# Attention rounds reordered to pairs, V, pairs, side steps, with late reading of projections

### What does this kernel compute?

```python
# attention 0 (rope): cam keeps the first 51 and the last 256 of 512 keys
Q = Q * cos + _rotate_half(Q) * sin
K = K * cos + _rotate_half(K) * sin
scores = jnp.where(cam, einsum('bhqd,bhkd->bhqk', Q, K) / np.sqrt(hd), neg)
probs = jax.nn.softmax(scores, axis=-1)
...  # one key's value is added to later values by a Bernoulli gate
out = einsum('bhqk,bhkd->bhqd', probs, V) ... @ wo.T
x = _layernorm(x + out)
x = _layernorm(x + moe(x))
# attention 1: q, k, v with biases, softmax over all 512 keys
x = _layernorm(x + attn1(x))
x = _layernorm(x + ffn(x))
```

### What does the change do?

In each round the side steps had three places: behind the first pair, behind the second, behind the last. Now there are two: `side[0]` with the V matmuls in the middle, and `side[1]` at the end of the round. The tables of side steps are rewritten, so that some steps move by one or two rounds. In the plain layer `chunk(1, 0)` moves ahead of the rounds. VectorE and ScalarE no longer follow the list itself but `lagged(plan)`: a run of `chunk`, `turn` and `value` steps is taken behind the next max unit, unless another side step comes first. TensorE, GpSimd and the DMA queue keep the list. The matmuls and their operands are the same.

```diff
--- before.py
+++ after.py
@@ -46,6 +46,7 @@
 SCORE_N, MAX_N = 2, 3
 HSLOTS = 4
 CSLOTS = 4
+LATE = ("chunk", "turn", "value")
 MOE_ORDER = [(0, 0), (0, 1), (0, 2), (1, 0), (0, 3), (1, 1), (1, 2), (1, 3)] + \
     [(n, blk) for n in range(2, GROUPS) for blk in range(B)]
 
@@ -81,18 +82,19 @@
         plan += maxima(0, 8) + guards(1) + maxima(8, 16) + chunks(1, 0) + maxima(16, 32) + [("shift", 0, 0)] + chunks(1, 1) + [("stack", 1, 0)]
         plan += maxima(32, lead)
         slots = [
-            lambda b: ([], [("guard", b + 2, 0)], []),
-            lambda b: ([("heads", b - 1, 3)], [("guarded", b + 2, 0)], [("guard", b + 2, 1)]),
-            lambda b: ([("out", b - 1, 0)], [("guarded", b + 2, 1)], [("chunk", b + 1, 2)]),
-            lambda b: ([("shift", b, 1)], [("turn", b + 1, 2)], [("proj", b - 1, 0)]),
-            lambda b: ([("heads", b, 0)], [("clamp", b + 1, 2)], [("mend", b - 1, 0), ("proj", b - 1, 1)]),
-            lambda b: ([("chunk", b + 1, 3)], [("turn", b + 1, 3)], [("mend", b - 1, 1)]),
-            lambda b: ([("clamp", b + 1, 3), ("stack", b + 1, 1)], [("norm", b - 1, 0)], [("pick", b + 1, 0)]),
-            lambda b: ([("heads", b, 1)], [("gate", b + 1, 0), ("norm", b - 1, 1)], [("gate_v", b + 1, 0)]),
-            lambda b: ([("gate_p", b + 1, 0)], [("gate_m", b + 1, 0)], [("chunk", b + 2, 0)]),
-            lambda b: ([("turn", b + 2, 0)], [("shift", b + 1, 0)], [("clamp", b + 2, 0)]),
-            lambda b: ([("heads", b, 2)], [("chunk", b + 2, 1)], [("turn", b + 2, 1)]),
-            lambda b: ([("clamp", b + 2, 1), ("stack", b + 2, 0)], [("value", b + 1, 0)], [("value", b + 1, 1)]),
+            lambda b: ([], [("chunk", b + 1, 2)]),
+            lambda b: ([("heads", b - 1, 3)], [("turn", b + 1, 2)]),
+            lambda b: ([("out", b - 1, 0), ("clamp", b + 1, 2)], [("chunk", b + 1, 3)]),
+            lambda b: ([("shift", b, 1)], [("turn", b + 1, 3)]),
+            lambda b: ([("clamp", b + 1, 3), ("stack", b + 1, 1), ("heads", b, 0)], [("proj", b - 1, 0), ("guard", b + 2, 0)]),
+            lambda b: ([("guarded", b + 2, 0), ("guard", b + 2, 1), ("pick", b + 1, 0)],
+                       [("mend", b - 1, 0), ("proj", b - 1, 1), ("guarded", b + 2, 1)]),
+            lambda b: ([("mend", b - 1, 1)], [("gate", b + 1, 0)]),
+            lambda b: ([("heads", b, 1), ("norm", b - 1, 0), ("gate_v", b + 1, 0)], [("chunk", b + 2, 0)]),
+            lambda b: ([("gate_p", b + 1, 0), ("gate_m", b + 1, 0), ("norm", b - 1, 1)], [("turn", b + 2, 0)]),
+            lambda b: ([("clamp", b + 2, 0), ("shift", b + 1, 0)], [("chunk", b + 2, 1)]),
+            lambda b: ([("heads", b, 2)], [("turn", b + 2, 1)]),
+            lambda b: ([("clamp", b + 2, 1), ("stack", b + 2, 0), ("value", b + 1, 0)], [("value", b + 1, 1)]),
         ]
 
         ahead = {0: [("fetch", 0, 0)], 3: [("split", 0, 0), ("split", 0, 1)], 4: [("logits", 0, 0), ("split", 1, 0)],
@@ -103,24 +105,24 @@
     else:
         plan += [("xt", 0, 0), ("xt", 0, 1)] + chunks(0, 0, 1) + [("stack", 0, 0)]
         plan += chunks(0, 2, 3) + [("stack", 0, 1), ("value", 0, 0), ("value", 0, 1), ("xt", 1, 0), ("xt", 1, 1)]
-        plan += maxima(0, 32) + [("shift", 0, 0)] + maxima(32, lead)
+        plan += maxima(0, 12) + chunks(1, 0) + maxima(12, 32) + [("shift", 0, 0)] + maxima(32, lead)
         slots = [
-            lambda b: ([("chunk", b + 1, 0)], [], []),
-            lambda b: ([("heads", b - 1, 3)], [], [("chunk", b + 1, 1)]),
-            lambda b: ([("out", b - 1, 0), ("stack", b + 1, 0)], [], []),
-            lambda b: ([("proj", b - 1, 0)], [], []),
-            lambda b: ([("proj", b - 1, 1)], [], [("chunk", b + 1, 2)]),
-            lambda b: ([("heads", b, 0)], [], [("norm", b - 1, 0)]),
-            lambda b: ([("shift", b, 1)], [], [("norm", b - 1, 1)]),
-            lambda b: ([("chunk", b + 1, 3)], [], []),
-            lambda b: ([("value", b + 1, 0), ("stack", b + 1, 1)], [], []),
-            lambda b: ([("heads", b, 1)], [], []),
-            lambda b: ([("value", b + 1, 1)], [], []),
-            lambda b: ([("xt", b + 2, 0)], [], []),
-            lambda b: ([("xt", b + 2, 1)], [], []),
-            lambda b: ([("heads", b, 2)], [], []),
-            lambda b: ([("shift", b + 1, 0)], [], []),
-            lambda b: ([], [], []),
+            lambda b: ([], [("chunk", b + 1, 1), ("stack", b + 1, 0)]),
+            lambda b: ([], [("heads", b - 1, 3)]),
+            lambda b: ([], [("out", b - 1, 0)]),
+            lambda b: ([], [("proj", b - 1, 0)]),
+            lambda b: ([], [("proj", b - 1, 1)]),
+            lambda b: ([("norm", b - 1, 0)], [("heads", b, 0)]),
+            lambda b: ([("norm", b - 1, 1)], [("shift", b, 1)]),
+            lambda b: ([], [("chunk", b + 1, 2)]),
+            lambda b: ([], [("chunk", b + 1, 3), ("stack", b + 1, 1)]),
+            lambda b: ([], [("heads", b, 1)]),
+            lambda b: ([], [("value", b + 1, 0)]),
+            lambda b: ([], [("xt", b + 2, 0), ("xt", b + 2, 1)]),
+            lambda b: ([], [("value", b + 1, 1)]),
+            lambda b: ([], [("heads", b, 2)]),
+            lambda b: ([], [("shift", b + 1, 0)]),
+            lambda b: ([], [("chunk", b + 2, 0)]),
         ]
 
         ahead = {r: [("convert", r - 6, 0)] for r in range(6, 6 + F_CH)}
@@ -131,11 +133,11 @@
         for r in range(rounds):
             side = [[step for step in part if 0 <= step[1] < B and step not in taken] for part in slots[r](b)]
             if b == B - 1:
-                side[2] += ahead.get(r, [])
+                side[1] += ahead.get(r, [])
             units = maxima(64 * b + lead + 2 * (32 * r // rounds), 64 * b + lead + 2 * (32 * (r + 1) // rounds))
             before = [("pv", (b * rounds + r - 1) // rounds, (r - 1) % rounds)] if b or r else []
-            plan += [("score", b, 4 * r)] + units[0:1] + side[0] + [("score", b, 4 * r + 1)] + units[1:2] + side[1]
-            plan += [("score", b, 4 * r + 2)] + units[2:3] + before + [("score", b, 4 * r + 3)] + units[3:4] + side[2] + units[4:]
+            plan += [("score", b, 4 * r)] + units[0:1] + [("score", b, 4 * r + 1)] + units[1:2] + side[0] + before
+            plan += [("score", b, 4 * r + 2)] + units[2:3] + [("score", b, 4 * r + 3)] + units[3:4] + units[4:] + side[1]
     plan += [("pv", B - 1, rounds - 1)] + after[0] + [("heads", B - 1, 3)] + after[1] + [("out", B - 1, 0)] + after[2]
     for i in range(2):
         plan += [("proj", B - 1, i)] + [("mend", B - 1, i)] * rope
@@ -145,6 +147,23 @@
 def group_end(n):
 
     return G_CH * (max(k for k, (g, _) in enumerate(MOE_ORDER) if g == n) + 1)
+
+
+def lagged(plan):
+
+
+    scores = [i for i, step in enumerate(plan) if step[0] == "score"]
+    out, held = plan[:scores[0]], []
+    for step in plan[scores[0]:]:
+        if step[0] in LATE:
+            held.append(step)
+            continue
+        if step[0] not in ("score", "max", "pv"):
+            out, held = out + held, []
+        out.append(step)
+        if step[0] == "max":
+            out, held = out + held, []
+    return out + held
 
 
 def max_unit(n):
@@ -326,6 +345,7 @@
             L = Phase()
             L.n, L.rope, L.per_quad, L.rounds = n, r, per_quad, 4 * per_quad
             L.plan = attention_plan(per_quad, r)
+            L.late = lagged(L.plan)
             L.use = misc_uses(L.plan)
             L.misc_ready = sem(f"l{n}_misc_ready")
             L.max_ready = sem(f"l{n}_max_ready")
@@ -619,7 +639,7 @@
                 nc.scalar.activation(c_t[blk % 3][:], spread_b[blk][0:E_N, :], ACT.Copy).then_inc(moe.ct_done, 1)
 
             def attention(L):
-                for kind, b, j in L.plan:
+                for kind, b, j in L.late:
                     step = (kind, b, j)
                     if kind == "xt":
                         u = L.use[step]
```

### Where does the old version spend its time?

How to read it: one execution, slowest core, us unless ns; L and a number is a source line. 1 busy time by engine, 2 the same in 40 slices (tenths; PEclk the granted TensorE clock), 3 DMA queues, 4 the chain that set the end, 5 groups by cost and what they waited for, 6 DMA issues and landing times.

```text
span 1344.7 us, 16280 instructions
## 1 busy us (share of the span) xinstructions
PE 1170.6 (87%) x5872; PEld 753.0 (56%) x5872; DVE 820.4 (61%) x1674; ACT 479.6 (36%) x866; POOL 179.1 (13%) x121
## 2 busy tenths in 40 slices
PE   5589898989867899999999998669798989899996
PEld 2243343435436788888888887433343333268885
DVE  3465576575857666665765656466677778545444
ACT  0014454545422322222222222104465757742221
POOL 5411131121013000110110100410000000010000
PEclk9678998989558999999999999757899989999999
DMA  6631323331012332223223121073525253000000
GB/s 217 100 60 31 67 52 64 49 64 37 1 40 65 103 88 97 92 64 98 87 64 102 61 63 34 32 125 61 98 56 96 56 94 113 2 0 17 8 9 31
DMA packets 51601, 87.35 MB, mean 65 GB/s; under 512 B 11169, under 2 KB 20929, under 8 KB 50113
## 3 DMA queue, kind: packets, MB, share of 16 engines
q1 hardware_dynamic: 51520, 86.32, 26.8%
HBM read 68.57 MB, written 17.72 MB: 64 GB/s over the span
## 4 chain that ended last, share of the span: by engine, by line
PE 68%; DVE 15%; DMA 5%; ACT 3%; issue 3%; POOL 3%; SPq 2%; DVEq 0%; POOLq 0%; ACTq 0%
PE bank L1277 23%; PE bank L1286 13%; PE bank L1239 8%; PE bank L1224 8%; PE bank L1164 6%; DVE mx L966 4%; DMA ks<-park 3%; PE bank L1205 3%; SPq L498 2%; PE bank L1189 2%; PE bank L1249 1%; ACT probs L675 1%; PE bank L1268 1%; PE bank L1111 1%; DMA park<-st_lo 1%
## 5 line engine op out<-in xcount | busy, mean ns | idle before, releaser
L966 DVE TENSOR_REDUCE mx<-bank 128x1 f32<-128x307 f32 (+1 forms) x512 | 270.5, 575 | 94.9 <-PE bank L1205 93.0
L675 ACT ACTIVATE probs<-bank 128x512 f32<-128x512 f32 (+1 forms) x448 | 247.9, 593 | 193.6 <-PE bank L1224 191.0
L1205 PE MATMUL bank<-ks,qs 48*128 48x308 f32 (+1 forms) x512 | 203.5, 481 | 50.8 <-DMA ks<-park 29.9
L1224 PE MATMUL bank<-qs,ks 64*128 64x512 f32 (+1 forms) x448 | 189.9, 493 | 18.3 <-ACT probs L675 18.1
L1224 PEld LDWEIGHTS bank<-qs,ks 64*128 64x128 f32 (+1 forms) x448 | 74.5, 186 | 187.5 <-ACT probs L675 132.7
L1277 PE MATMUL bank<-x_th,m_hi 128*128 128x512 f32 x384 | 152.8, 398 | 6.6 <-DVE prod L1031 6.6
L716 ACT ACTIVATE silu<-bank 128x512 f32<-128x512 f32 x96 | 57.4, 598 | 282.6 <-PE bank L1277 282.5
L1277 PE MATMUL bank<-x_th,m_lo 128*128 128x512 f32 x384 | 152.2, 396 | 0.0
L1277 PE MATMUL bank<-x_tl,m_hi 128*128 128x512 f32 x384 | 150.8, 393 | 0.0
L1205 PEld LDWEIGHTS bank<-ks,qs 48*128 48x128 f32 x512 | 92.0, 206 | 96.4 <-DVE mx L966 50.3
L1031 DVE TENSOR_TENSOR prod<-bank,silu 128x512 f32<-128x512 f32 x96 | 66.2, 690 | 123.0 <-PE bank L1277 122.9
(11 more groups left out here) (166 smaller groups left out, 1672.6 us busy)
## 6 DMA issues: line engine op xcount, KB each, us to landing
qs<-park SPq DMA_DIRECT2D x96, 128.0 KB, 4.4
c_wide<-park_c SPq DMA_DIRECT2D x64, 192.0 KB, 2.8
m_raw<-in_moe SPq DMA_DIRECT2D x8, 1152.0 KB, 6.6
c_wide<-park_c SPq DMA_DIRECT2D x64, 128.0 KB, 2.9
park<-st_hi SPq DMA_DIRECT2D x24, 256.0 KB, 2.0
park<-st_lo SPq DMA_DIRECT2D x24, 256.0 KB, 2.3
ks<-park SPq DMA_DIRECT2D x48, 128.0 KB, 7.6
c_wide<-park_c SPq DMA_DIRECT2D x64, 64.0 KB, 2.7
```

The lines of the kernel that those rows point to most:

```text
L675: nc.scalar.activation(probs[0:n, s % P_RING, :], score_b[s % SCORE_N][0:n, :], ACT.Exp, scale=HD ** -0.5).then_inc(L.exp_done, 1)
L966: V.reduce_max(mx[:, par, qt, h:h + 1], max_b[n % MAX_N][:, first:], AX).then_inc(L.max_done, 1)
L1205: mm(max_b[n % MAX_N][:, first:], qs[b % 2][rows, h // 2, qt * P:(qt + 1) * P], ks[b % 2][rows, h // 2, first:], start=True, stop=True).th ...
L1224: mm(score_b[s % SCORE_N][0:n, :], ks[b % 2][rows, h // 2, at:at + n], qs[b % 2][rows, h // 2, :], start=True, stop=True).then_inc(L.score ...
```

### How fast was the old version?

| what | value |
|---|---|
| median of 3 runs | 1347.87 us (1339.3 to 1354.29) |
| profiled execution | 1346.5 us, span 1344.7 us |
| PE / PEld / DVE / ACT / POOL busy | 87% / 56% / 61% / 36% / 13% |
| rope attention, 96 to 385 us: PE busy, granted clock | 258.83 us of 289, 0.86 |
| plain attention, 940 to 1186 us: PE busy, granted clock | 219.46 us of 246, 0.96 |
| the same stretch: DVE busy, ACT busy, DMA share | 168.24 us, 150.28 us, 0.36 |
| DMAs ks<-park of 128 KB, issue to landing | 7.6 us, median |
| a head transpose of round 13 of block 0, plain layer | starts at 979.30 us |

### Faster or slower?

Run time went up by 3.0%.

The changed kernel took 1380.2 us (median of 4 runs, 1378.27 to 1384.25), the kernel before 1345.45 us beside it. The ratio is 1.0295, 95% interval 1.0261 to 1.033: slower by about 35 us, where 1338 us had been forecast. The profiled execution's span is 1379.9 us against 1344.7 us.

A forecast was written before the change was run, and what follows sets the result against it. The prediction took TensorE to bound both attentions and summed 1347.9 us less 14 (rope layer) plus 5 (plain layer) to 1338 us, range 1322 to 1353 us. Chances: faster by over 1% 0.40, within 1% 0.45, slower 0.15.

The forecast's parts named there:

- TensorE sets the time, with VectorE and ScalarE well below it.: Both attentions: TensorE busy 258.83 of 289 us and 219.46 of 246 us, so only its idle time and breaks can change.
- Rope layer, waits taken off (11.9 us).: Rope layer: two waits for gathered keys (7.3 us) and waits at the maxima's transposes (4.6 us) go, 11.9 us gained.
- joined pairs (6 us): Rope layer: about 9 breaks between pairs and full-array steps go per block, 36 in all at 0.17 us, 6 us gained.
- small waits (3 us): Rope layer: small waits for maxima and head copies shrink, perhaps 3 us gained.
- 7 us held back for bursts of maxima on three banks: Rope layer: gain counted as 14 instead of 21 us, since VectorE gets maxima in bursts with only three banks.
- new waits for keys (7.5 us): Plain layer: last projection about 1.75 rounds later, some 4 us nearer its use; new wait of 2.5 us in three blocks.
- back 3 us at the other half: Plain layer: the gather of the keys' other half starts a round earlier and gives back perhaps 3 us.
- 3 us at the maxima: Plain layer: the maxima's way through DRAM loses a round of slack, some 3 us lost.
- Plain layer, joined pairs about 2 us.: Plain layer: it already ran as two pairs, V, two pairs, side steps, so joining gains only about 2 us.
- Late reading, taken as a small gain.: Plain layer: lag gains, given no size of their own, counted inside the net loss of about 5 us.
- The strongest way to the other side (1363 us): Plain gathers miss by 5 us at seven places, rope bursts waiting for max banks eat its gain: 1363 us; slower 0.15.
- The sum.: Whole kernel: 1347.9 us less 14 us in the rope layer plus 5 us in the plain layer, given as 1338 us.

### Why the forecast failed

The main cause of the 2.95% is the place of the plain layer's projections and gathers. Some were moved closer to their use, and none far enough from it: the keys land some 20 us after the start of their last projection (972.08 to 992.68 us in one block, 20.6), and TensorE had reached their first use after about 18 us (20.6 less the wait of 2.71). In the plain layer's rounds TensorE waited six times for gathered keys (18.8 us, against 13.9 us in three waits before) and twice for the maxima sent through DRAM (4.3 us, against none). The lower clock behind such waits cost more than the waits: the rounds took 277 us instead of 252, at a mean granted clock of 0.86 instead of 0.96, and in 20.2 of these 25 us TensorE was busy with nearly the same matmuls (245.46 us against 225.29). With only these steps placed one to three rounds earlier (head transposes and values were moved to fill their places) the ratio to the kernel before was 1.0004 instead of 1.0295 (1337.06 us), no such wait was left in the rounds, and their granted clock was 0.99.

With the plain layer's part of the change undone altogether the ratio was 1.0126, so that part costs 1.7 points. What is left, 1.3%, is the rope layer's loss. By stages of the profiled executions the rope layer, from the start to the experts' first matmul, lost 11.5 us where a gain of 14 had been forecast, and the plain layer lost 22.8 us (328.3 against 305.5) where a loss of 5 had been forecast. Three other kernels with the old plain layer took 299.9 to 301.2 us for it, so its loss may be as large as 28 us. The plain layer is the larger loss, the rope layer the larger miss.

Point by point:

- *"TensorE sets the time, with VectorE and ScalarE well below it."* True as a share (VectorE 61% before) and misleading. VectorE does the row maxima between its side steps, and there are three banks for them. In the rope layer two slots now kept VectorE away from them for about 4 us, and TensorE stood up to 4.01 and 4.18 us there.
- *Rope layer, waits taken off (11.9 us).* Right: the two waits for keys (7.3 us) were gone, and the waits at the maxima's transposes fell from 4.6 us in four to 0.2 in one.
- *Rope layer, joined pairs (6 us), small waits (3 us), and 7 us held back for bursts of maxima on three banks: net gain 14 us.* The step that failed is the size of the 7 us. TensorE's waits for maxima in these rounds rose from 7.5 us in 19 to 30.6 us in 26: 23.1 us more. With the order alone changed in the rope layer (every side step in its old round, no slot over 3 us of VectorE work, no late reading) they were 12.1 us, and the experts started 9.6 us earlier than before instead of 11.5 later. These 9.6 us do not measure the joined pairs: waits for keys fell too (to 3.4 us), waits for exponentials rose from 4.0 to 11.1 us, the execution was the fastest of its twelve, and the whole kernel's ratio was 0.9986 (0.996 to 1.0011). No run isolates the 6 and the 3 us.
- *Plain layer, new waits for keys (7.5 us), back 3 us at the other half, 3 us at the maxima.* The mechanism and the waits were right: the three new waits for the second half of the keys came to 8.0 us (2.71, 2.28, 3.04), those for the first half went from 13.9 to 10.8 (5.87, 2.33, 2.57), the maxima's to 4.3; in all 9.2 us more, where 7.5 had been forecast. The step that failed is what a wait costs: each was priced at its own length, and the clock behind it at nothing. The busy time grew by 20.2 us. TensorE idled 2.71 us at 990 us and then ran about 9 us at half clock, by estimate 4.5 us of work more. At the end it was worse. After a wait of 2.17 us for the maxima most of the last rounds, which have no maxima to keep TensorE busy, came every 4.55 us; at full clock, as in the kernel before (last two rows), they come every 3.1:

```profile
1185.38 0.50 PE L1244 MATMUL bank<-qs,ks 64*128 64x512 f32 x2 [2.17 <-DMA qs<-park_m]
1197.25 1.28 PE L1244 MATMUL bank<-qs,ks 64*128 64x512 f32 x2 [0.69 <-ACT probs L695]
1201.80 1.28 PE L1244 MATMUL bank<-qs,ks 64*128 64x512 f32 x2 [0.69 <-ACT probs L695]
```
```profile
1152.79 0.99 PE L1224 MATMUL bank<-qs,ks 64*128 64x512 f32 x2 [0.68 <-ACT probs L675]
...
1155.89 0.98 PE L1224 MATMUL bank<-qs,ks 64*128 64x512 f32 x2 [0.68 <-ACT probs L675]
```

- *Plain layer, joined pairs about 2 us.* Not measured. With the gathers in time the layer took 283.5 us against 305.5 before, but the three waits before (13.9 us) and the lower clock behind them (some 20 us at half clock against 5, by estimate 7.5 us of work) account for nearly all of the 22 us.
- *Late reading, taken as a small gain.* It was a loss: without it the ratio was 1.0179 instead of 1.0295. In the rope layer a projection that VectorE reads one max later makes GpSimd's sum late, and the clamp that needs the sum holds VectorE; the four waits of TensorE behind it were 1.48 to 1.98 us and fell to 0.76 to 1.13. That is 3.3 us, and the experts started 4.8 us earlier; where the rest of the loss lies is not shown.
- *The strongest way to the other side (1363 us)* named both mechanisms, gathers that miss and bursts that find no bank, but without the clock, and so stopped 17 us short.
- *The sum.* 1347.9 - 14 + 5 is 1338.9, not 1338; nothing hangs on it.

What stays open is how the rope layer's loss divides. The new table and late reading together are shown to be its cause: the rope layer's whole change, with the plain layer as before, gave a ratio of 1.0126 (1.0076 to 1.0176), the new order in its rounds alone 0.9986, and the experts start 20 to 21 us later with the first than with the second. Of that, 4.8 us went with late reading alone. The share of each slot is not shown. Moving three VectorE steps out of its two fullest slots cut the waits for maxima from 45.8 to 36.5 us and the ratio to 1.0165, but in the one profiled execution, the slowest of four, the experts started no earlier; there new waits for `pick` (2.60 and 1.75 us) and 30 us at the lower clock stood against the gain. One full slot put into the kernel before cost nothing (ratio 1.001): in two of three blocks TensorE had stood there for keys in any case.

### What carries over to other kernels?

Before moving a step that feeds a chain through DMA, write down how long the chain takes (here some 20 us from projection to landed keys) and how much work the new place leaves ahead of its use; count rounds of the block that has the least side work, not of the fullest one (block 0, which has no output steps of a block before it, waited 5.87 us for the first half of the keys, the next two 2.33 and 2.57). Price a wait of TensorE at more than its length where the stage runs at full clock: here 2.7 us idle were followed by 9 us at half clock, and nine more microseconds of waits came with 20 of longer busy time. And where TensorE waits in order for an engine with few banks between them, look at that engine's longest stretch away from those banks, not at its share of busy time.

### What did the runs show of the hardware?

A wait of 2.71 us was enough to drop the clock from 1.00 to 0.50 for about 9 us, in a stage where TensorE was busy without a gap on both sides; after another of 2.57 us, which ended at 1102.89 us, it stayed at 1.00 to about 1112 us, and then, behind a wait of only 0.72 us, it was 0.50 from 1112 to 1114 and 1.00 again from 1116. So the length of a wait does not tell by itself what follows it. Two kernels with the same plain layer took 316.4 and 328.3 us for it, at mean clocks of 0.87 and 0.83; the difference is mostly clock. In dense rounds the clock came back, as at 1002 us; in the sparse last rounds it stayed low for most of them (mean 0.62 from 1192 to 1217 us), though the same rounds kept 1.00 in the kernel before (1150 to 1180 us).

A VectorE operation over 512 columns that took 0.42 us alone took 1.50 us beside a GpSimd add, and two small ones took 1.47 us together, beside an add of 1.28 us:

```profile
199.85 0.42 DVE L780 TENSOR_SCALAR mask<-o_raw 128x512 uint8<-128x512 f32 x1
...
200.68 1.39 POOL L594 TENSOR_TENSOR tmp<-tmp,scratch 128x512 f32<-128x512 f32 x1 [5.11 <-DVE tmp L781]
200.85 1.50 DVE L780 TENSOR_SCALAR mask<-x_t 128x512 uint8<-128x512 f32 x1
```

The first row is the operation alone, the last one the same operation beside the add. The row maxima, which read PSUM, were not held: two took 0.85 us at 202.61 us beside such an add. This agrees with the Trainium skill, "SBUF — State Buffer", section "SBUF: two separate sides": VectorE, when it runs in a 2-port mode or has two inputs in SBUF, and GpSimd share one pair of SBUF ports as an exclusive lock, so that the later one waits for the whole instruction. In this kernel it lengthens a slot in which `guard`, whose GpSimd half follows at once, stands ahead of another VectorE step on SBUF.
